# Three-deep x rings, a re-ordered prologue, wy first in a slot, centering in column halves, and a new split of the expert sums

## The edit

- `x1` and `xs` become rings of three pairs; `xin` and `xn` go: x is loaded into `x1`, and the centered x is kept in `xs`, both updated in place.
- The `wy` of a slot is the first thing that DVE does in it.
- Each centering matmul (128x128) becomes two of 128x64, one for each half of the columns, and they come just before the `y` matmuls in PE's slot.
- GpSimd adds four pairs of `wy` a chunk (two before), DVE adds the four sums into `x1` (six additions before).
- In the prologue the powers of pair 0 are three Newton steps on DVE, the first group's weights and first `xs` are made on DVE, most weights are loaded by ACT's queue, pair 1 is loaded and centered ahead of pair 0's normalization, and the table is new: pair 0's second group of weights is turned in slot 0 (-43 before), the third in slot 14 (2 before).
- The table of the later pairs is new as well. In the diff, the first two tables are those of pairs 1 to 7 and of pair 0, and the third holds what pair 1 has of its own; the last part shows the second centering, and the first one is split in the same way.

```diff
-SUMMED = (1, 3)
-JOINS = (1, 4, 3, 5, 6, 7)
-JOIN_AT = (7, 8, 9, 10, 11, 12)
-STORE_AT = 13
+XBUF = 3
+SUMMED = (1, 3, 5, 7)
+JOINS = (1, 3, 5, 7)
+JOIN_AT = (7, 9, 11, 13)
+STORE_AT = 14
...
-LEAD = 90
+LEAD = 98
...
     for r in range(1, PAIRS):
-        t0 = BODY * r - LEAD + (7 if r == 1 else 0)
+        t0 = BODY * r - LEAD
         for k in range(CH):
-            at["load", r, k] = t0 + 2 * k - 10
-            at["center1", r, k] = t0 + 2 * k
-            at["norm1", r, k] = t0 + 33 + k
-            at["add1", r, k] = t0 + 44 + k
-            at["center2", r, k] = t0 + 45 + k
-            at["norm2", r, k] = t0 + 62 + k
-        for q, (var, store) in enumerate(((9, 10), (15, 16))):
...
-        for name, when in (("vload1", 18), ("pow1", 20), ("rstore1", 25), ("repeat1", 26), ("total", 40),
...
-        for name, when in (("var2", (50, 54)), ("vstore2", (51, 55)), ("vload2", (53, 57)), ("pow2", (53, 57)),
-                           ("rstore2", (56, 60)), ("repeat2", (57, 61)), ("logits", (67, 72)), ("turn_l", (68, 73)),
-                           ("weights", (77, 86)), ("turn_w", (79, 88)), ("wstore", (80, 89))):
+            at["load", r, k] = t0 + 2 * k
+            at["center1", r, k] = t0 + 11 + 2 * k
+            at["norm1", r, k] = t0 + 40 + k
+            at["add1", r, k] = t0 + 52 + 2 * k
+            at["center2", r, k] = t0 + 53 + 2 * k
+            at["norm2", r, k] = t0 + (73 + k if k < 4 else 75 + k)
+        for name, when in (("vload1", 27), ("pow1", 27), ("rstore1", 33), ("repeat1", 34), ("total", 47),
...
+        for name, when in (("var1", (18, 24)), ("vstore1", (19, 25)), ("var2", (60, 66)), ("vstore2", (61, 67)),
+                           ("vload2", (63, 69)), ("pow2", (63, 69)), ("rstore2", (67, 72)), ("repeat2", (68, 73)),
+                           ("logits", (77, 82)), ("turn_l", (78, 83)), ("weights", (87, 97)), ("turn_w", (89, 99)),
+                           ("wstore", (90, 100))):
...
-                        ("turn_l", (-65, -53, -41)), ("weights", (-56, -44, -32)), ("turn_w", (-55, -43, 2)),
-                        ("wstore", (-54, -42, 3)), ("repeat", (-53, -41, -35))):
+                        ("turn_l", (-51, -39, 3)), ("weights", (-42, -25, 12)), ("turn_w", (-41, 0, 14)),
+                        ("wstore", (-40, 1, 15)), ("repeat", (-39, 2, 5))):
...
-                        ("var1", (-47, -45)), ("vstore1", (-46, -44)), ("vload1", (-39,)), ("pow1", (-38,)),
-                        ("rstore1", (-37,)), ("repeat1", (-36,))):
+    for k in range(CH):
+        at["load", 1, k] = -101
+        at["center1", 1, k] = -91 + k
+        at["norm1", 1, k] = -41 + k
+    for name, slots in (("var1", (-84, -83)), ("vstore1", (-83, -82)), ("vload1", (-81,)), ("pow1", (-80,)),
+                        ("rstore1", (-59,)), ("repeat1", (-55,))):
...
+            def rsqrt(out, v, n):
...
+                a, b, y0 = na[:, 0:n], nb[:, 0:n], seed[:, 0:n]
+                after(nc.vector.tensor_scalar(y0.bitcast(i32), v.bitcast(i32), -0.5, 1597463007.0, ALU.mult, ALU.add))
+                for last in (False, False, True):
+                    after(nc.vector.tensor_tensor(a, y0, y0, ALU.mult))
+                    after(nc.vector.scalar_tensor_tensor(out=b, in0=a, scalar=-0.5, in1=v, op0=ALU.mult, op1=ALU.mult))
+                    ins = nc.vector.scalar_tensor_tensor(out=out if last else y0, in0=b, scalar=1.5, in1=y0,
+                                                         op0=ALU.add, op1=ALU.mult)
...
+                s = m - OUT_LAG
+                if 0 <= s < BODY * PAIRS:
+                    j, e = s // NE, s % NE
...
+                    nc.vector.scalar_tensor_tensor(out=wy[:, e, :], in0=y[:, e % 2, 0:N], scalar=b2t[:, e:e + 1],
+                                                   in1=wb[:, j % WBUF, e, :], op0=ALU.add, op1=ALU.mult
+                                                   ).then_inc(wy_ready, 1)
...
-                    nc.tensor.matmul(center2_bank(r, k), cmat[:], x1[:, r % 2, k, :], start=True, stop=True
-                                     ).then_inc(c2_psum, 1)
+                    for i in range(IMG):
+                        part = slice(i * C, (i + 1) * C)
+                        last = nc.tensor.matmul(center2_bank(r, k)[part], cmat[:, part], x1[:, r % XBUF, k, :],
+                                                start=True, stop=True)
+                    last.then_inc(c2_psum, 1)
```

More of the change, by code:

```diff
@@ L55, in schedule @@
     at = {}
+    for r in range(1, PAIRS):
+        t0 = BODY * r - LEAD
[7 more added lines that the diff above has]
+        for name, when in (("vload1", 27), ("pow1", 27), ("rstore1", 33), ("repeat1", 34), ("total", 47),
+                           ("hidden", 48), ("out", 49), ("gate", 50)):
+            at[name, r, 0] = t0 + when
+        for name, when in (("var1", (18, 24)), ("vstore1", (19, 25)), ("var2", (60, 66)), ("vstore2", (61, 67)),
+                           ("vload2", (63, 69)), ("pow2", (63, 69)), ("rstore2", (67, 72)), ("repeat2", (68, 73)),
+                           ("logits", (77, 82)), ("turn_l", (78, 83)), ("weights", (87, 97)), ("turn_w", (89, 99)),
+                           ("wstore", (90, 100))):
+            for i, w in enumerate(when):
+                at[name, r, i] = t0 + w
+        for n in range(8):
+            at[f"route{n}", r, 0] = t0 + 79 + n
+            at[f"route{n}", r, 1] = t0 + 88 + n
@@ L86, in schedule @@
     for k in range(CH):
         at["center1", 0, k] = -100 + k
[L88 to L93, removed]
[3 rows of a table removed]
-                        ("turn_l", (-65, -53, -41)), ("weights", (-56, -44, -32)), ("turn_w", (-55, -43, 2)),
-                        ("wstore", (-54, -42, 3)), ("repeat", (-53, -41, -35))):
+        at["norm1", 0, k] = -75 + k
@@ new lines, in schedule @@
+        at["add1", 0, k] = -64 + k
+        at["center2", 0, k] = -64 + k
+    for name, slots in (("var1", (-93, -92)), ("vstore1", (-93, -92)), ("vload1", (-91,)), ("pow1", (-86,)),
+                        ("rstore1", (-90,)), ("repeat1", (-89,)), ("fold", (-82,)), ("total", (-68,)),
+                        ("hidden", (-67,)), ("out", (-66,)), ("gate", (-65,)),
[3 rows of a table added]
+                        ("turn_l", (-51, -39, 3)), ("weights", (-42, -25, 12)), ("turn_w", (-41, 0, 14)),
+                        ("wstore", (-40, 1, 15)), ("repeat", (-39, 2, 5))):
@@ L101, in schedule @@
     for n in range(8):
[L102 to L106, removed]
-                        ("var1", (-47, -45)), ("vstore1", (-46, -44)), ("vload1", (-39,)), ("pow1", (-38,)),
-                        ("rstore1", (-37,)), ("repeat1", (-36,))):
+        at[f"route{n}", 0, 0] = -50 + n
+        at[f"route{n}", 0, 1] = -33 + n
+        at[f"route{n}", 0, 2] = 4 + n
+    for k in range(CH):
+        at["load", 1, k] = -101
[3 more added lines that the diff above has]
+                        ("rstore1", (-59,)), ("repeat1", (-55,))):
         for i, slot in enumerate(slots):
             at[name, 1, i] = slot
[L111 to L114, removed]
     return at
@@ L165, in build @@
         r2 = sb("r2", [128, 3, 4 * CH])
+        na = sb("na", [128, CH * CH])
+        nb = sb("nb", [128, CH * CH])
+        seed = sb("seed", [128, CH * CH])
         lrow = sb("lrow", [128, N])
+        warm = sb("warm", [P, 1])
         ssum = sb("ssum", [128, CH])
@@ L210, in build @@
                              "fold_psum", "fold_sb"))
-        x_loaded = [sem(f"x_loaded{k}") for k in range(CH)]
-        x1_free = [[sem(f"x1_free{b}_{k}") for k in range(CH)] for b in range(2)]
+        x_loaded = [[sem(f"x_loaded{b}_{k}") for k in range(CH)] for b in range(XBUF)]
+        x1_free = [[sem(f"x1_free{b}_{k}") for k in range(CH)] for b in range(XBUF)]
+        wb_first = [sem(f"wb_first{a}") for a in range(NE // 2)]
+        newton = sem("newton")
         wb_loaded = [sem(f"wb_loaded{b}") for b in range(WBUF)]
@@ L268, in build, with wb_due, early_bank, center1_bank @@
         loads += [(code[:], codes), (b1t[:], b1.rearrange("e f -> f e")), (w2[:], W2.rearrange("e f c -> f e c"))]
-        def first_center1(k):
+        def wb_due(j):
+            return 32 * (j // WBUF + (j % WBUF > 0))
+        def early_bank(k):
             return z[:, k // 2, k % 2, 0:N] if k < 4 else y[:, k - 4, 0:N] if k < 6 else cen[:, 0:N]
+        def center1_bank(r, k):
+            return early_bank(k) if r < 2 else cen[:, 0:N]
         def center2_bank(r, k):
-            return cen[:, 0:N] if r else y[:, k % 2, 0:N]
+            return cen[:, 0:N] if r else early_bank(k)
+        def rb1(r):
+            return wb[:, 2, :, :].rearrange("p e n -> p (e n)")[:, 0:HW] if r == 1 else rb[:]
         block = ctx.enter_context(nc.Block())
@@ L283, in slot @@
                     sp.wait_ge(added, len(JOINS) * nth(r, k))
-                    sp.dma_start(out_v[r, :, k * N:(k + 1) * N], x1[:, r % 2, k, :]).then_inc(x1_free[r % 2][k], 16)
```

(146 more changed lines are left out.)

63 lines of the change are left out of this document (23 added, 40 removed), and 6 rows, old and new, of the table t0.

## The program it belongs to

```python
# x: (16, 64, 56, 56) f32
def block(x):
    n = layer_norm_over_channels(x, eps=1e-6)
    # the FFT mask and the sum over all positions leave one value per channel:
    y = sum_over_positions(n) * mask[:, H // 2, W // 2]
    gate = sigmoid(relu(y @ w1.T) @ w2.T)
    x = x + n * gate[:, :, None, None]
    t = to_tokens(x)                                # 16 x 3136 tokens of 64 channels
    f = layer_norm_over_channels(t, eps=1e-5)
    p = softmax(f @ gate_w + gate_b)                # 8 experts, the two best keep their weight
    for e in range(8):
        t = t + cw[:, e, None] * (gelu(f @ W1[e] + b1[e]) @ W2[e] + b2[e])
    return from_tokens(t)
```

## The kernel as it stood

| | before |
|---|---|
| time, median of 3 runs | 1114.87 us (1112.43 to 1118.34) |
| profiled execution: its own time / its span | 1115.74 / 1113.9 us |
| PE busy | 964.0 us, 87% |
| DVE busy | 681.9 us, 61% |
| ACT busy | 538.1 us, 48% |
| POOL busy | 369.7 us, 33% |
| granted TensorE clock over the span | 0.94 |

### Its profile

The page is one execution under the profiler, slowest core; times in us unless marked ns, Lnnn a source line. Parts: engine busy times, 40 slices in busy tenths (PEclk is TensorE's granted clock), DMA queues, the critical chain, the costliest instruction groups (busy, mean ns, idle before and its releaser), DMA issues.

```text
span 1113.9 us, 13744 instructions
## 1 busy us (share of the span) xinstructions
PE 964.0 (87%) x4286; PEld 325.1 (29%) x4286; DVE 681.9 (61%) x1274; ACT 538.1 (48%) x696; POOL 369.7 (33%) x233
## 2 busy tenths in 40 slices
PE   5226499898899999989899899989899899899998
PEld 2101132233223333223223332323333332233332
DVE  3222275478547874578546775578656775596666
ACT  1012254555455554545455554545455454455554
POOL 1141311552252423452162513552162512522111
PEclk8565599999999999999999999999999999899999
DMA  4224367848684795649584695649676594558660
GB/s 92 59 78 109 83 139 187 182 95 192 164 191 94 164 224 123 143 106 221 135 194 109 144 219 127 142 109 222 147 172 134 129 210 102 134 124 182 149 149 25
DMA packets 48335, 158.76 MB, mean 143 GB/s; under 512 B 21160, under 2 KB 37000, under 8 KB 41096
## 3 DMA queue, kind: packets, MB, share of 16 engines
q1 hardware_dynamic: 48264, 157.88, 62.4%
HBM read 142.60 MB, written 15.25 MB: 142 GB/s over the span
## 4 chain that ended last, share of the span: by engine, by line
PE 60%; issue 16%; POOL 13%; DVE 7%; DMA 2%; ACT 1%; SPq 1%; DVEq 0%; POOLq 0%; ACTq 0%
PE z L740 25%; PE y L831 25%; POOL r L399 5%; POOL r L405 4%; PE cen L785 3%; PE cen L775 3%; DVE x L603 2%; DVE wy L658 2%; POOL wy L432 2%; DMA vt<-v_rows 1%; DMA v_rows<-vr 1%; DVE x L644 1%; PE misc L765 1%; PE misc L757 1%; PE misc L803 1%
## 5 line engine op out<-in xcount | busy, mean ns | idle before, releaser
L447 ACT ACTIVATE g<-z,b1t 128x896 f32<-128x896 f32 x448 | 436.4, 1005 | 368.4 <-PE z L740 368.3
L658 DVE SCALAR_TENSOR_TENSOR wy<-y,b2t,wb 128x448 f32<-128x448 f32 x448 | 303.6, 679 | 222.1 <-PE y L831 220.6
L831 PE MATMUL y<-g,w 128*64 128x448 f32 x1792 | 400.6, 563 | 26.6 <-DVE wy L658 26.4
L740 PE MATMUL z<-xs,w1c 64*128 64x448 f32 x1792 | 402.5, 568 | 2.8 <-ACT g L447 2.8
L432 POOL TENSOR_TENSOR wy<-wy 128x448 f32<-128x448 f32 x112 | 151.9, 1357 | 423.1 <-DVE wy L658 423.1
L603 DVE TENSOR_TENSOR x<-x,wy 128x448 f32<-128x448 f32 x336 | 218.0, 649 | 38.7 <-POOL wy L432 37.1
L740 PEld LDWEIGHTS z<-xs,w1c 64*128 64x128 f32 x1792 | 156.1, 188 | 247.3 <-issue 172.2
L831 PEld LDWEIGHTS y<-g,w 128*64 128x64 f32 x1792 | 106.8, 137 | 270.2 <-issue 163.2
L405 POOL TENSOR_TENSOR r<-vt,neg_half 128x21 f32<-128x21 f32 (+2 forms) x17 | 70.1, 4124 | 157.8 <-DMA vt<-v_rows 151.9
L399 POOL TENSOR_TENSOR r<-vt,neg_half 128x49 f32<-128x49 f32 x8 | 66.9, 8359 | 68.1 <-DMA vt<-v_rows 68.1
L426 POOL TENSOR_TENSOR xs<-x,rb 128x448 f32<-128x448 f32 x56 | 66.5, 1211 | 16.0 <-DMA rb<-r_rows 16.0
(11 more groups left out here) (76 smaller groups left out, 337.4 us busy)
## 6 DMA issues: line engine op xcount, KB each, us to landing
wb<-w_rows SPq DMA_DIRECT2D x112, 896.0 KB, 10.7
rb<-r_rows SPq DMA_DIRECT2D x30, 448.0 KB, 5.1
xin<-in_x_dram SPq DMA_DIRECT2D x56, 224.0 KB, 4.9
out_dram<-x SPq DMA_DIRECT2D x56, 224.0 KB, 9.6
rb<-r_rows SPq DMA_DIRECT2D x34, 336.0 KB, 5.8
w_rows<-wgt_t SPq DMA_DIRECT2D x7, 112.0 KB, 1.8
v_rows<-vr SPq DMA_DIRECT2D x34, 5.2 KB
wb<-in_L_ffn_W_dram SPq DMA_DIRECT2D x2, 256.0 KB
```

Source lines behind the costliest of these rows:

```text
L447: nc.scalar.activation(g[:, m % GBUF, :, :], z[:, m % 2, :, 0:N], ACT.Gelu, bias=b1t[:, e:e + 1]).then_inc(gelu_done, 1)
L658: nc.vector.scalar_tensor_tensor(out=wy[:, e, :], in0=y[:, e % 2, 0:N], scalar=b2t[:, e:e + 1], in1=wb[:, j % WBUF, e, :], op0=ALU.add, op ...
L740: last = nc.tensor.matmul(z[:, s % 2, i, 0:N], w1c[part, e, :], xs[part, r % 2, k, :], start=True, stop=True)
L831: last = nc.tensor.matmul(y[i * C:(i + 1) * C, s % 2, 0:N], w2[:, e, :], g[:, s % GBUF, i, :], start=True, stop=True)
```

## Measured

The edit cost 2.9% of the run time.

| | before | after |
|---|---|---|
| time, median | 1115.23 us (1112.43 to 1118.34) | 1149.1 us (1147.22 to 1151.79) |
| profiled execution: its time / its span | 1115.74 / 1113.9 us | 1147.22 / 1145.3 us |
| PE busy | 964.0 us | 964.2 us |
| DVE busy | 681.9 us | 641.9 us |
| POOL busy | 369.7 us | 468.9 us |

After over before is 1.0288, with a 95% interval of 1.0253 to 1.0322; the plain quotient of the two medians, 1.030, lies inside it. DVE got 40 us lighter, PE was busy for the same time, and the kernel got 34 us slower.

A forecast was written before the change was run, and what follows sets the result against it. PE was taken to bound the kernel once the first y matmul runs: start 104 + PE's work 895 + PE's idle time 70 = 1069 us, range 1040 to 1100.

The forecast's parts named there:

- The body starts earlier: Start of the body: the first y matmul runs near 104 us, 33 earlier than the 136.9 us of before.
- TensorE's work: PE's busy time after the first y: 904 us, less 11 from some 98 centerings, plus 2 for late weights, gives 895.
- The holes: PE's idle time behind the first y, 73 us before, stays at 70 us, as gains and GpSimd powers nearly cancel.
- The strongest way to the other side: GpSimd powers overrun their slack, 56 us more PE holes; prologue gains only 10 us: 1151 us; slower had chance 0.09.
- The sum: Whole kernel: start of y at 104, PE's work of 895 and PE's idle time of 70 us give 1069 us.
- Both savings that the forecast named: In PE's body: most of center2's 20 us of waiting is freed, and some waits for turned weights, by earlier powers.

## Afterwards

### Why the prediction was wrong

The forecast was 1069 us, 4% faster; the changed kernel took 1149.1 us, 3% slower. The main cause is where two small loads stand in the order of issue of SP's DMA queue: in the new table of slots a 14 KB load of variances follows 2 x 896 KB of repeated routing weights, and lands 10.6 us after its issue where it had taken 2.2, and a 10.5 KB load follows the repeated reciprocals and takes 6.0 us where it had taken 1.7. With these two loads one slot earlier, and nothing else altered, the changed kernel took 1060.6 us; and the kernel before, with its transfers of repeated routing weights two slots earlier and so ahead of the first of the two loads, took 1150.7 us and not 1114.5. The cause is shown in both directions, the second less purely: that edit also put a part of the repeated reciprocals behind a wide transfer.

How a load of 14 KB holds the whole kernel: GpSimd stands at the power (the reciprocal square root) that needs it, 14.75 us in the pair looked at, and the sums of expert outputs queue behind. VectorE stands at the addition that needs a sum (8.0 us there), so it makes no `wy` and frees no PSUM bank of y, the output of the second expert layer, and TensorE stands for 6.0 us at its next y. Over the run VectorE's additions waited 105 us for GpSimd, 22 with the loads in time. The granted clock drops with the stop: it was 1.00 up to 700 us, fell to 0.50, the lower of its two levels, within the gap from 699.5 to 705.5 us, and was still 0.50 from 706 to 708 us, where four matmuls of y took 1.76 us and not 0.92. Of the 87 us by which the spans of the changed kernel and of the same kernel with both loads in time differ, 63 are TensorE's holes (117 against 54 us), 27 its slower work on the same 4327 matmul records (916 against 889 us), less 3 us of a later start.

Step by step:

- *The body starts earlier, near 104 us where it was 137.* The direction was right, the size was not: the first y ran at 112.6 us, a gain of 24 and not 33. The chain of waits to it runs through the turn of pair 0's second group of weights, which the change puts into slot 0: TensorE turned it at 105.9 us, and the first z of the body came behind that. The forecast's start had only the third group in it.
- *TensorE's work falls to 895 us, 11 of it saved by centering in halves.* In the changed kernel it was 916 us, because the clock was 0.95 and not 0.99; with the loads in time it was 889 us, so this term was right but for the clock, which fell in the gaps. With the halves alone undone in that kernel, TensorE was busy 903 us and the time rose by 1.4% of the time of before, some 15 us; 11 were forecast, which is within the error. Beside the centering itself (0.95 to 0.90 us), the y behind it got shorter, 1.65 to 1.50 us for a pair of y steps at the full clock. That fits what the Trainium skill says in TensorEngine Tiling (Array Packing), Key Properties, that a change of tiling mode drains TensorE: a centering in two column halves has the shape of the y that follows.
- *The holes stay at 70 us, since shorter waits of the centerings and of the turned weights pay for powers that stand in front of sums.* This step failed. The holes were 117 us. The argument counted how long a power takes, and the slots between a sum and its addition, but not when the power's operand comes: it never followed SP's queue, where the table moves a wide transfer from behind the small load to in front of it. Loads in time give 54 us, even less than forecast. Both savings that the forecast named came: behind the first y, TensorE's waits for turned weights went from 13 us to none, and those of the second centerings from 20 to 12 us, with and without the late loads.
- *The strongest way to the other side: 1151 us.* Its number is near the measured one, its mechanism is not. It wanted 56 us from powers overrunning their slack, waits of the centerings as before, and a prologue that gains only 10 us. The prologue gained 24, and with the loads in time the split of the sums cost 11 us (1060.6 against 1049.3 us with the old split), with 22 us of waits at VectorE's additions against none. With the loads late the same split cost 34 us: slack of two slots was nearly enough for a power, and far from enough for a power behind a late load.
- *The sum, 1069 us.* With the loads in time the time was 1060.6 us, near the forecast, and that is partly luck: the start came 11 us later than forecast, the work was 6 us and the holes were 16 us less.

The Trainium skill, in DMA: Bandwidth & Descriptors, Queues, rings and completion order, says that SP has one ring on each of the 16 DMA engines and that descriptors on an engine are consumed in ring order. The traces agree: in three kernels in which the 14 KB load was issued behind wide transfers on SP's queue it landed after 8.7 to 10.6 us in the median, and in the others, in which it was issued ahead of them, after 1.9 to 2.2 us.

What stays open: why the second load, late by 4 us, costs as much (4.2 points of the time before) as the first, late by 8 (3.6 points); TensorE's holes say the same, 31 and 32 us. And no run issued a small load from another engine's queue beside a wide transfer on SP's, so the runs show that the order of issue decides, and not whether another queue would have spared the load.

### What to carry to other kernels

When a table of slots is moved, write out the order of issue of each DMA queue as well: a small load on a latency-bound chain wants to stand ahead of any wide transfer in the same queue, even by one slot. An engine that runs both a chain of latencies and part of the throughput work can pass a late operand on to all the engines behind it, so ask of each long instruction not only how long it takes but when its operand arrives. Not every late transfer costs: in the two fastest kernels here, the changed one with both loads in time and the same with the old sums, a 10.5 KB store of reciprocals landed after 7.2 and 10.5 us. Where a bundle of changes loses time, compare how long each instruction waits for a DMA: here two numbers in the table stood between a loss of 3% and a gain of 5%.

### What the runs showed of the hardware

- A load of 14 KB issued 2.1 us behind the first of two 896 KB transfers on the same queue landed some 10 us after its own issue (10.6 us in the median over the run), and 1.9 us after it in the median when issued ahead of them.
- A stop of TensorE was paid about one and a half times. With both loads in time, against the changed kernel, holes fell by 63 us and the busy time on as many matmul records by 27 us, with the granted clock at 0.98 and not 0.95; with the old sums in both, they fell by 45 and 20 us (0.97 to 1.00); and in the kernel before, with the wide transfers put ahead of the load, they rose by 24 and 12 us (0.99 to 0.97). With one load at a time in the changed kernel the share varies: holes fell by 32 us and busy time by 6 for the first, by 31 and 21 us for the second.
- A change of the centering's shape was seen mostly in its neighbour: 0.05 us in the centering, and 0.15 us in the pair of y steps behind it. A pair of y steps behind z, or behind a full centering, took 1.65 us; behind a centering in column halves, 1.50 us.
